# Attention with causal blocks and unmasked blocks in separate banks, and q, k, v and their projections in unsplit fp32

## The diff under test

q, k, v, the attention's input and the combined weights stay whole in fp32: `rotate` writes `dense` itself, the copies to a high part on ScalarE and the subtractions for a low part on GpSimd and VectorE are gone, and each product is one fp32 matmul in place of three fp32r ones. Of the scores, the two causal blocks (keys and queries of the same half) share banks 2 to 5, two 256-column parts each, and are clipped and masked by two sweeps of VectorE with a 128 x 128 limit table. The unmasked block (keys 0 to 127, queries 128 to 255) goes to banks 6 and 7, and is clipped by a third sweep without a table. `weigh` of macro `k - 1` comes in macro `k` and writes bank 0. Banks 6 and 7 are shared with the turns of the output, the v projection, the turned input of the next tile and the logits, so the order of these on every engine changes too. Stages one, two and four are as they were.

```diff
--- before.py
+++ after.py
...
-    causal = np.where(np.arange(T)[None, :] >= np.arange(P)[:, None], CLIP, MASKED)
-    out[:, C_LIM:C_STEP] = np.concatenate([causal, causal[:, 0:P], causal[:, 0:P]], 1)
+    out[:, C_LIM:C_STEP] = np.where(np.arange(P)[None, :] >= np.arange(P)[:, None], CLIP, MASKED)
...
-        wqkv_hi = sb("wqkv_hi", [P, SIDES * HALVES * P + P], R32)
-        wqkv_lo = sb("wqkv_lo", [P, SIDES * HALVES * P + P], R32)
+        wqkv = sb("wqkv", [P, SIDES * HALVES * P + P])
...
-        axh = cut("axh", 2 * TILE, ("p (a t) -> p a t", dict(a=2)), R32)
-        axl = cut("axl", 2 * TILE, ("p (a t) -> p a t", dict(a=2)), R32)
-        dense = cut("dense", RING * 2 * SIDES * HALVES * T, ("p (n a k t) -> p n a k t", dict(n=RING, a=2, k=SIDES * HALVES)), R32)
-        rot = cut("rot", 2 * 2 * T, ("p (a t) -> p a t", dict(a=2)))
+        ax = cut("ax", 2 * TILE, ("p (a t) -> p a t", dict(a=2)))
+        dense = cut("dense", RING * SIDES * HALVES * T, ("p (n k t) -> p n k t", dict(n=RING, k=SIDES * HALVES)))
+        used[0] += 2 * P
...
-        probs_first = cut("probs_first", 2 * 8 * T, ("p (a q i t) -> p a q i t", dict(a=2, q=4, i=2)))
-        probs_second = cut("probs_second", 2 * 8 * P, ("p (a q i t) -> p a q i t", dict(a=2, q=4, i=2)))
+        probs = cut("probs", 2 * 2 * 16 * P, ("p (a u q c i t) -> p a u q c i t", dict(a=2, u=2, q=4, c=2, i=2)))
...
+        def slots(r):
             n, side = r // SIDES, r % SIDES
-            return dense[:, n % RING, part, HALVES * side:HALVES * side + HALVES, :].rearrange("p k t -> p (k t)")
-
-
-        def out_bank(n):
-            return 6 if n == BATCH - 1 else 7
+            return dense[:, n % RING, HALVES * side:HALVES * side + HALVES, :]
+
+
+        def turn_bank(t):
+            return 7 if t else 0
+
+
+        def last_bank(t):
+            return 7 if t < NT - 2 else 0
+
+
+        def last_out_bank(n):
+            return 6 if n < BATCH - 1 else 7
+
+
+        def unmasked(k):
+            return probs[:, k % 2, 1, :, 0, :, :].rearrange("p q i t -> p q (i t)")
+
+
+        def unmasked_banks():
+            return ps[:, 6:8, :].rearrange("p u (h c) -> p (u h) c", h=2)
...
-            def low_half(r):
-                pool.wait_ge(a_hi, r + 1)
-                pool.tensor_tensor(slots(r, LO), rot[:, r % 2, :], slots(r, HI).bitcast(F32), ALU.subtract).then_inc(a_lo, 1)
...
-            def exp_first(k, pair):
-                act.wait_ge(a_cl, 3 * k + pair + 1)
-                p = probs_first[:, k % 2, 2 * pair:2 * pair + 2, :, :].rearrange("p q i t -> p (q i t)")
-                act.activation(p, p, ACT.Exp, scale=12.0 ** -0.5).then_inc(a_p, 1)
-
-
-            def exp_second(k):
-                act.wait_ge(a_cl, 3 * k + 3)
-                p = probs_second[:, k % 2, :, :, :].rearrange("p q i t -> p (q i t)")
-                act.activation(p, p, ACT.Exp, scale=12.0 ** -0.5).then_inc(a_p, 1)
-
-
-            def high_half(r):
-                n = r // SIDES
-                act.wait_ge(a_qk, r + 1)
-                if n >= RING:
-                    act.wait_ge(a_s, 3 * HALVES * (n - RING + 1))
-                act.activation(slots(r, HI), rot[:, r % 2, :], ACT.Copy).then_inc(a_hi, 1)
+            def exp_unmasked(k):
+                act.wait_ge(a_ur, k + 1)
+                act.activation(unmasked(k), unmasked(k), ACT.Exp, scale=SCALE).then_inc(a_pu, 1)
+
+
+            def exp_diagonal(k, pair):
+                act.wait_ge(a_cl, 2 * k + pair + 1)
+                p = probs[:, k % 2, 0, 2 * pair:2 * pair + 2, :, :, :].rearrange("p q c i t -> p (q c i t)")
+                act.activation(p, p, ACT.Exp, scale=SCALE).then_inc(a_pd, 1)
...
-            def turned_low_part(t, par):
-                dve.wait_ge(a_x, t + 1)
-                if t >= 2:
-                    dve.wait_ge(a_proj, (t - 1) * STEPS)
-                    dve.wait_ge(a_vdone, t - 1)
-                dve.tensor_tensor(axl[:, par, :], ps[:, 0, :], axh[:, par, :].bitcast(F32), ALU.subtract).then_inc(axl_ready, 1)
...
             def rotate(r):
+                n = r // SIDES
                 dve.wait_ge(a_proj, r + 1)
-                if r >= 2:
-                    dve.wait_ge(a_lo, r - 1)
+                if n >= RING:
+                    dve.wait_ge(a_su, 2 * HALVES * (n - RING + 1))
                 at = C_TABQ if r % SIDES else C_TABK
-                dve.tensor_tensor(rot[:, r % 2, :].rearrange("p (k t) -> p k t", k=HALVES),
+                dve.tensor_tensor(slots(r),
                                   ps[:, project_bank(r), :].rearrange("p (k t) -> p k t", k=HALVES),
                                   cst[:, at:at + T].unsqueeze(1).broadcast_to([P, HALVES, T]), ALU.mult).then_inc(a_qk, 1)
...
+            diagonal_limits = cst[:, C_LIM:C_LIM + P].unsqueeze(1).broadcast_to([P, 8, P])
+
+
+            def clip_diagonal(k, pair):
                 if k >= 2 and pair == 0:
                     dve.wait_ge(a_av, k - 1)
-                dve.wait_ge(a_s, 3 * k + pair + 1)
-                dve.scalar_tensor_tensor(probs_first[:, k % 2, 2 * pair:2 * pair + 2, :, :].rearrange("p q i t -> p (q i) t"),
-                                         ps[:, 2 + 2 * pair:4 + 2 * pair, :].rearrange("p q (i t) -> p (q i) t", i=2), -CLIP, first_limits,
+                dve.wait_ge(a_sd, 2 * k + pair + 1)
+                dve.scalar_tensor_tensor(probs[:, k % 2, 0, 2 * pair:2 * pair + 2, :, :, :].rearrange("p q c i t -> p (q c i) t"),
+                                         ps[:, 2 + 2 * pair:4 + 2 * pair, :].rearrange("p q (c t) -> p (q c) t", c=4), -CLIP, diagonal_limits,
                                          ALU.max, ALU.min).then_inc(a_cl, 1)
 
 
-            def clip_second(k):
-                dve.wait_ge(a_s, 3 * k + 3)
-                dve.scalar_tensor_tensor(probs_second[:, k % 2, :, :, :].rearrange("p q i t -> p q (i t)"), ps[:, 2:6, 0:T], -CLIP, second_limits,
-                                         ALU.max, ALU.min).then_inc(a_cl, 1)
+            def clip_unmasked(k):
+                dve.wait_ge(a_su, 2 * k + 2)
+                dve.tensor_scalar(unmasked(k), unmasked_banks(), -CLIP, CLIP, ALU.max, ALU.min).then_inc(a_ur, 1)
...
                     if live(s - 1):
-                        clip_first(k, 0)
-                    if m % 2 == 0 and is_seq(n - 1):
-                        add_blocks(n - 1)
+                        clip_diagonal(k, 0)
+                        clip_diagonal(k, 1)
                     if live(s - 1):
-                        clip_first(k, 1)
+                        clip_unmasked(k)
                     if live(s):
                         rotate(s * STEPS + steps_at(m)[0])
-                    if live(s - 1):
-                        clip_second(k)
+                    if m % 2 and is_seq(n):
+                        block_stats(n)
+                    if m == (1 if s else 0) and live(s + 1):
+                        joined_moments(dve, norms[2], s + 1, 1 - par)
+                    if m % 2 == 0 and is_seq(n):
+                        add_blocks(n)
+                    if m % 2 and is_seq(n + 1):
+                        normalise(n + 1)
                     if live(s) and m % 2 == 0:
                         rotate(s * STEPS + steps_at(m)[1])
-                    if m % 2 == 0 and is_seq(n):
-                        normalise(n)
-                    if m % 2 and is_seq(n - 1):
-                        block_stats(n - 1)
-                        if n % SEQS == 0:
-                            keep_moments(n // SEQS - 1)
-                    if m == 0 and s == 0:
-                        block_moments(dve, norms[2], 1, 1, [])
-                    if m == (1 if s else 0) and live(s + 1):
-                        joined_moments(dve, norms[2], s + 1, 1 - par)
-                    if m == 3:
-                        block_moments(dve, norms[2], s + 2, par, [])
                     if s == 0 and m == 2:
                         residual(NT - 1, f_down, 1.0 / 127.0 ** 2, resid2, 7)
                         dve.wait_ge(norms[1].turned, NT)
                         norm_apply(dve, norms[2], 1, 1)
-                    if m == 3 and live(s + 1):
-                        turned_low_part(s + 1, 1 - par)
...
                 for half in range(HALVES):
                     o = (HALVES * ((side - 1) % SIDES) + half) * P
-                    for i, (w, xs) in enumerate(((wqkv_hi, axh), (wqkv_lo, axh), (wqkv_hi, axl))):
-                        mm = pe.matmul(ps[:, bank, half * T:(half + 1) * T], w[:, o:o + P], xs[:, par, toks], start=(i == 0), stop=(i == 2))
+                    mm = pe.matmul(ps[:, bank, half * T:(half + 1) * T], wqkv[:, o:o + P], ax[:, par, toks], start=True, stop=True)
                 mm.then_inc(a_proj, 1)
 
 
-            def values(t, par, members):
+            def values(t, par):
                 pe.wait_ge(a_x, t + 1)
-                pe.wait_ge(axl_ready, t + 1)
                 o = SIDES * HALVES * P
-                for n in members:
```

(215 more changed lines are left out.)

115 lines of the change are left out of this document (45 added, 70 removed).

## What the kernel has to compute

```python
def _layernorm(x, axis=-1, eps=1e-05):
    m = jnp.mean(x, axis=axis, keepdims=True)
    v = jnp.var(x, axis=axis, keepdims=True)
    return (x - m) / jnp.sqrt(v + eps)

# L1 attention: x (16, 256, 128), 16 heads, D_H = 8, D_HR = 4, latent 32
    d_qk = D_H + D_HR
    c_q = x @ W_DQ
    Qc = (c_q @ W_UQ).reshape(B, S, N_HEADS, D_H).transpose(0, 2, 1, 3)
    Qr = rope((c_q @ W_QR).reshape(B, S, N_HEADS, D_HR).transpose(0, 2, 1, 3))
    c_kv = x @ W_DKV
    Kc = (c_kv @ W_UK).reshape(B, S, N_HEADS, D_H).transpose(0, 2, 1, 3)
    Kr = rope((x @ W_KR)[:, None, :, :])            # shared by the heads
    V = (c_kv @ W_UV).reshape(B, S, N_HEADS, D_H).transpose(0, 2, 1, 3)
    Q, K = concatenate([Qc, Qr]), concatenate([Kc, Kr])
    scores = jnp.clip(jnp.einsum('bhqd,bhkd->bhqk', Q, K), -80.0, 80.0)
    scores = jnp.where(causal, scores, -jnp.inf)
    weights = jax.nn.softmax(scores / jnp.sqrt(jnp.float32(d_qk)), axis=-1)
    attn = jnp.einsum('bhqk,bhkd->bhqd', weights, V)
    return attn.transpose(0, 2, 1, 3).reshape(B, S, N_HEADS * D_H) @ W_O

    x = x + L0_attn(_layernorm(x), ...)   # time mixing with a decayed scan
    x = x + L0_ffn(_layernorm(x), ...)    # gated, hidden width 384
    x = x + L1_attn(_layernorm(x), ...)
    x = x + L1_ffn(_layernorm(x), ...)    # 8 experts, 512 wide, gates cut at the 3072nd smallest logit
```

## The kernel as it stood

| | |
|---|---|
| time, median of 3 runs | 467.88 us (467.57 to 468.0) |
| profiled execution, its own time | 467.67 us |
| its span, slowest core | 465.9 us (the eight cores 453.0 to 465.9) |
| TensorE (PE) busy, matmuls | 396.4 us, 85% |
| TensorE weight loads (PEld) busy | 276.1 us, 59% |
| VectorE (DVE) busy | 338.1 us, 73% |
| ScalarE (ACT) busy | 258.5 us, 55% |
| GpSimd (POOL) busy | 172.6 us, 37% |
| mean granted TensorE clock, slowest core | 0.936 |
| chain that ended last | PE 52%, DVE 25%, issue 11%, ACT 6%, POOL 3% |

### Profiler output for the unedited kernel

How to read it: one execution, slowest core, us unless ns; L and a number is a source line. 1 busy time by engine, 2 the same in 40 slices (tenths; PEclk the granted TensorE clock), 3 DMA queues, 4 the chain that set the end, 5 groups by cost and what they waited for, 6 DMA issues and landing times.

```text
span 465.9 us, 8851 instructions; the slowest of 8 cores (453.0 to 465.9 us)
## 1 busy us (share of the span) xinstructions
PE 396.4 (85%) x3323; PEld 276.1 (59%) x3323; DVE 338.1 (73%) x875; ACT 258.5 (55%) x418; POOL 172.6 (37%) x181
## 2 busy tenths in 40 slices
PE   3899999859999578788979889798898859999994
PEld 2566666548879555565657656576566545544441
DVE  4576677687896567698787958879498754477683
ACT  3566657623333356577575756767477662344454
POOL 1365536241112426262492743827426320000003
PEclk9999999989999759898998979989799996999999
DMA  7950000000000000000000000000000000000000
GB/s 208 329 189 1 1 1 1 1 0 1 1 2 1 0 1 2 0 1 3 1 1 3 1 1 1 1 4 1 2 1 1 1 2 0 0 1 1 0 1 23
DMA packets 3610, 9.25 MB, mean 20 GB/s; under 512 B 336, under 2 KB 2000, under 8 KB 3312
## 3 DMA queue, kind: packets, MB, share of 16 engines
q1 hardware_dynamic: 3568, 8.70, 6.0%
HBM read 8.43 MB, written 0.26 MB: 19 GB/s over the span
## 4 chain that ended last, share of the span: by engine, by line
PE 52%; DVE 25%; issue 11%; ACT 6%; POOL 3%; DMA 1%; DVEq 0%; POOLq 0%; SPq 0%; ACTq 0%
PE ps L1423 8%; PE ps L1397 7%; PE ps L1375 5%; PE ps L1478 5%; PE ps L1488 4%; DVE probs_first L1015 4%; DVE probs_second L1022 4%; PE ps L1386 3%; ACT xn L368 3%; PE ps L1257 3%; PE ps L1233 2%; PE ps L1234 2%; DVE search_halves L1177 2%; DVE fh L947 2%; PE ps L1466 2%
## 5 line engine op out<-in xcount | busy, mean ns | idle before, releaser
L528 POOL TENSOR_TENSOR dense<-rot,dense 128x512 fp32r<-128x512 f32 x48 | 61.5, 1284 | 111.6 <-ACT dense L694 111.4
L680 ACT ACTIVATE probs_first<-probs_first 128x1024 f32<-128x1024 f32 x64 | 67.7, 1059 | 43.8 <-DVE probs_first L1015 42.8
L1015 DVE SCALAR_TENSOR_TENSOR probs_first<-ps,cst 128x1024 f32<-128x1024 f32 x64 | 76.3, 1216 | 10.1 <-PE ps L1397 10.1
L1397 PE MATMUL ps<-dense 32*128 32x512 f32 (+1 forms) x768 | 53.6, 382 | 17.5 <-DVE probs_first L1015 9.5
L1022 DVE SCALAR_TENSOR_TENSOR probs_second<-ps,cst 128x1024 f32<-128x1024 f32 x32 | 39.2, 1225 | 31.4 <-PE ps L1397 30.3
L686 ACT ACTIVATE probs_second<-probs_second 128x1024 f32<-128x1024 f32 x32 | 33.9, 1059 | 33.6 <-DVE probs_second L1022 33.6
L1397 PEld LDWEIGHTS ps<-dense 32*128 32x128 f32 x768 | 32.6, 193 | 32.1 <-issue 16.5
L1423 PE MATMUL ps<-probs_first,vx 128*32 128x256 f32 x512 | 46.6, 440 | 0.8 <-ACT ot L772 0.8
L707 ACT ACTIVATE he<-ps,vec 128x512 f32<-128x512 f32 x32 | 22.0, 687 | 40.8 <-PE ps L1478 40.8
L335 POOL TENSOR_TENSOR rstd<-vareps,minus_half 128x4 f32<-128x4 f32 x24 | 24.5, 1020 | 44.6 <-DVE vareps L321 44.6
L694 ACT ACTIVATE dense<-rot 128x512 fp32r<-128x512 f32 x48 | 29.9, 622 | 10.4 <-DVE rot L987 10.1
(11 more groups left out here) (178 smaller groups left out, 893.4 us busy)
## 6 DMA issues: line engine op xcount, KB each, us to landing
w1s<-w_dram SPq DMA_DIRECT2D x1, 2048.0 KB, 11.9
w2s<-w_dram SPq DMA_DIRECT2D x1, 2048.0 KB, 17.5
fh<-ints_dram SPq DMA_DIRECT2D x1, 576.0 KB, 12.2
cst<-consts_dram SPq DMA_DIRECT2D x1, 513.5 KB, 5.8
x<-x_in SPq DMA_DIRECT2D x2, 256.0 KB, 5.1
wts<-weights_in_dram SPq DMA_DIRECT2D x1, 448.0 KB, 5.1
cst<-consts_dram SPq DMA_DIRECT2D x1, 320.0 KB, 6.5
out_dram<-yout SPq DMA_DIRECT2D x1, 256.0 KB, 2.3
```

Of the source, the lines that this page charges most:

```text
L528: pool.tensor_tensor(slots(r, LO), rot[:, r % 2, :], slots(r, HI).bitcast(F32), ALU.subtract).then_inc(a_lo, 1)
L680: act.activation(p, p, ACT.Exp, scale=12.0 ** -0.5).then_inc(a_p, 1)
L1015: dve.scalar_tensor_tensor(probs_first[:, k % 2, 2 * pair:2 * pair + 2, :, :].rearrange("p q i t -> p (q i) t"), ps[:, 2 + 2 * pair:4 + 2 ...
L1397: mm = pe.matmul(dst(q), dense[rows, ring, kp, KEY + j, keys], dense[rows, ring, qp, at:at + 2, queries], start=(i == 0), stop=(i == 2))
```

## Forecast, written ahead of the run

Neither TensorE nor VectorE was taken as full; the attention chain alternates between them. Seven steady tiles at 2 us less, 14 us, plus 3 us of filling gave 467.9 - 17 = 451 us, range 432 to 472.

## On the chip

Change in run time: -2.4%.

| | before | after |
|---|---|---|
| time, median | 467.94 us (467.57 to 468.16) | 456.93 us (455.15 to 458.0) |
| ratio to before | | 0.9762, 95% interval 0.9727 to 0.9796 |
| profiled execution, its own time | 467.67 us | 457.56 us |
| its span, slowest core | 465.9 us (core 4) | 455.8 us (core 6) |
| median of the eight cores' spans | 459.3 us | 450.9 us |

A forecast was written before the change was run, and what follows sets the result against it.

The forecast's parts named there:

- a shorter period of the steady tiles: Attention stage: a period of 26 us from about 28, 2 us in each of seven steady tiles, 14 us.
- The filling of the stage: Start of the attention stage: 3 us from the shorter filling of the first tile.
- the lower clock: TensorE in attention: at the lower clock (weigh 2.72 us instead of 1.44) its fp32 work lies in series with VectorE.
- The tile of 28 us as the starting point: Attention stage: 512 tokens take about 28 us, TensorE busy 24.6 and VectorE 21.6, neither full.
- Most of VectorE's wait ahead of the third clip: VectorE idles 4.2 us a tile awaiting the second key block's scores; banks 6 and 7 should remove most of it.
- Scores, forecast to fall from 1.55 to 1.44 us a macro: TensorE scores: 768 fp32 columns at 1.44 us against 0.97 + 0.58, minus 0.4 us a tile.
- Projections 0.71 to 0.96 us, v products from 1.7 to 0.96: TensorE: six projection steps add 1.5 us a tile; v products, from two stretches of 0.86, save 0.75.
- The clips keep their price: VectorE in attention: the clips keep their 96 sweeps of 1024 columns and their price.
- The way to slower, TensorE waiting in order for each unmasked clip: TensorE waits before the next macro's scores; 1 us more a tile gives 476 us; chance of slower 0.20.

## Looking back

### Why the prediction was right in direction, and which of its steps failed

The prediction was 451 us, range 432 to 472; measured were 456.9. The direction and the range held, a third of the forecast gain was missing, and the step that carried most of it was wrong: 14 of the 17 us were to come from a shorter period of the steady tiles, because VectorE would no longer wait ahead of its third clip. That the direction held was in good part luck. The median core's span fell by 8.4 us, and about 7 us of that came from the clock, for which the sum had nothing; without it about 1 us would be left (an estimate from the stages below). All that follows counts the six tiles of 512 tokens between the first and the last; a macro is a quarter of a tile.

**The main cause of the outcome is the end of the two-part numbers, not the new banks.** With q, k, v, input and weights in unsplit fp32 and all banks and the order of the work as before, the kernel took 454.1 us (ratio to the kernel before 0.9737, interval 0.9683 to 0.979); the full change has 0.9762 (0.9727 to 0.9796). The separate banks for the unmasked blocks added nothing to the time that can be measured; what they would do beside the two-part numbers was not run. The gain has two parts.

*The filling of the stage.* Between the first projections and the first clip lay a chain of GpSimd subtractions (`dense L528`) and of VectorE's low part (`axl L955`). Before, on the slowest core (start, duration, what):

```profile
150.48 0.64 ACT dense L694
...
151.19 1.29 POOL dense L528
152.47 0.97 POOL rstd L335
153.44 2.47 POOL dense L528 x2
...
157.13 0.63 ACT dense L694
157.76 0.49 ACT axh L646
...
158.28 0.70 DVE axl L955
...
159.12 2.79 PE ps L1386 x12
161.91 1.39 PE ps L1375 x6
163.29 1.64 PE ps L1397 x9
```

And after:

```profile
155.54 0.61 ACT ax L651
...
156.19 1.13 PE ps L1335 x4
157.33 1.09 PE ps L1354 x16
...
158.44 1.22 DVE probs L983
```

The first clip starts at 158.4 us instead of 164.9 (medians of the cores), 6.5 us where the prediction put 3; the first tile then takes 1.8 us longer, so that 4.7 us are left. With fp32 alone it starts at 160.7, and the first tile is 0.9 us shorter than before.

*The clock.* The prediction named the lower clock as a danger alone and put no gain down for it. Before, the six steady tiles held a median of 16.7 us at the lower of TensorE's two clocks (1.2 instead of 2.4 GHz), 27.3 us on the slowest core; after, none on any core, and none with fp32 alone. When the old kernel's pause of 1.45 to 1.61 us ahead of each tile's v products was filled with matmuls that nobody reads, all of that half clock went and the kernel took 457.4 us instead of 466.4, with tiles of 26.1 instead of 27.3 us: about 7 us over six tiles on the median core (6 x 1.2), more on the slowest, which sets the time. The Trainium skill (TensorE: Matmul & The Clock Gate, What's actually happening) says that the slow clock is the default and that activity lifts it; the filled pause agrees (half clock in the six tiles from a median of 16.7 us to none). But the pause is not the whole of it: with fp32 products, old banks and the pause put back (1.39 to 1.44 us) hardly any half clock came back, one stretch at 48 pauses where the kernel before has 33. So it is shown that the clock was worth this much and that the end of the two-part numbers also ends the half clock; by which of its effects, the shorter pause or the other work around it, stays open.

Point by point:

- *The tile of 28 us as the starting point.* This was the slowest core's, with stretches at half clock in it (granted clock 0.93 in that window). At full clock the old order needs 26.1 us. The forecast period of 26 us was thus no gain over the old order at full clock, and what was measured is 26.8. Here the sum went wrong: of the 14 us that it took from the steady tiles, the six gave 3.0 on the median core and 7.6 on the slowest, and the clock gave them.
- *Most of VectorE's wait ahead of the third clip, 4.2 us a tile, was to go with the new banks.* It went (24.0 to 1.6 us in 160 us of the trace), but it was not worth its length. With fp32 alone 17.7 us of it stayed, in tiles of 26.2 us. In the changed kernel VectorE waits elsewhere: 12.7 us for the output projection, 6.4 ahead of the causal clips, 5.5 ahead of the rotation.
- *Scores, forecast to fall from 1.55 to 1.44 us a macro.* They rose to 2.4. The price was taken from `weigh` (the product with v), where four matmuls run side by side; the unmasked scores were issued in two pairs of 0.63 us, as their four row groups share two banks, and the causal ones took 1.07 to 1.15. That is 3.4 us a tile more of TensorE instead of 0.4 less (4 x 0.85). On the old banks, with four row groups side by side each time, the fp32 scores of a macro took 1.08 to 1.20 and 0.64 to 0.76. With one of the two pairs left out, a tile was 0.4 us shorter and the kernel 8 us faster, mostly from the last tile on.
- *Projections 0.71 to 0.96 us, v products from 1.7 to 0.96.* Measured 0.86 to 1.06 and 1.09 us: about right.
- *The clips keep their price.* 1217 ns each, with and without the table: right.
- *The way to slower, TensorE waiting in order for each unmasked clip.* The wait is real: with one of the two pairs left out, three clips (about 3.6 us) and 2.2 to 3.6 us of TensorE alternate in the chain. Together with the pairs and the rest of the new order it makes a tile 0.6 us longer than fp32 on the old banks (26.8 against 26.2). What it costs at half clock no run shows, as there was none in the steady tiles.

The account in medians of the cores: filling -6.5 us, first tile +1.8, six tiles -3.0, which is about -7 from the clock and +4 from the longer tile (6 x 0.7), last tile to the end -1.1 (medians of parts add up only roughly to the 8.4 of the whole). Before, the slowest core lay 6.6 us behind the median core, mostly by its half clock in the six tiles; after, 4.9 us, by half clock behind them (21.9 us of it from the last tile on, against 6.9).

### What to carry to other kernels

Before a wait is priced, look at the granted clock of the stretch: a pause that brings half clock costs its own length once or twice more (behind pauses of 1.6 us the same tile took 26.7 us without half clock, 28.3 with one stretch of 3.4 us and 29.7 with 6.8), and a core that was spared it shows what the order of the work really needs. An engine's idle time is a gain only if what follows is ready: here the wait moved from the third clip to the next hand-over. A price of matmuls that run side by side holds for the banks that they have: four row groups on four banks took 0.64 to 0.76 us, the same four on two banks, issued as two pairs, 1.26. When a change does two things, run one of them alone; here one of the two gave all the gain that could be measured.

### What the runs showed of the hardware that was not expected

- Matmuls without use made a kernel faster: 18 of them, in the pauses of six tiles, took the half clock out of these tiles on all eight cores (466.4 to 457.4 us).
- At pauses of TensorE of 1.45 to 1.61 us, about 27 us apart, stretches of 3.4 or 6.8 us at half clock began in 33 of 48 cases; at pauses of 1.39 to 1.44 us amid fp32 products in 1 of 48.
- One stretch of 3.4 us at half clock made the same tile 1.6 us longer (26.7 to 28.3 us), one of 6.8 us 3.0 us longer.
- fp32 matmuls of 256 columns: two of them on two row groups took 0.63 us, hardly less than four on four row groups and four banks (0.64 to 0.76); eight over four row groups took 1.07 to 1.15 us.
